# Attention and mixture of experts: the first shared pair among the last weighted sums, token rows added by TensorE

## The chip, the cores and the metric

One core of a Trainium2 chip runs one program: causal attention, a layer norm, a mixture of experts, a second layer norm. The metric is the device time of a launch in microseconds (us), lower is better.

## The reference, cut to what matters

```python
B, T, C = 2, 1024, 256          # 16 heads over 4 key/value heads, head size 16
x = layernorm(x + attention(x))                     # softmax, causal
scores = sigmoid(x @ gate_w.T) + gate_b             # 16 experts
weights, indices = top_k(scores, 4);  weights /= weights.sum(-1)
shared = silu(x @ w1s) * (x @ w3s) @ w2s            # hidden width 176
routed = sum over the 4 chosen e: weights[e] * (silu((x @ w1[e]) * (x @ w3[e])) @ w2[e])
out = layernorm(x + shared + routed)
```

## The kernel before

A Python planner, `plan()`, makes one list `SEQ` for the attention, and every engine runs its share of it in this order, held together by semaphores. Its last items for a group of heads are the weighted sums (`pv`), their copy out of PSUM (`evac`), and the norm (`norm`, TensorE transposes and VectorE divides). The eight `scat` items on POOL each write 128 rows of a finished quarter of the tokens to DRAM, sorted by expert (`xs_scratch`), for each of the four choices.

The last quarter of the tokens (`LATE`) is finished inside the expert loop: its transposes, output projection, layer norm, gate, route (top 4, `hit`, `pick`, shares), rank (`slotu`: the slot of each row in `xs_scratch`), and the list of row tiles per expert. `SLOTS` gives each step a place (i, half) in iteration i of the loop. `BI`, the first free slot of each expert, is the first thing that the list makes.

The expert loop has 48 pairs of two 128-row tiles: shared pairs 0 to 5, 40 routed pairs (numbers 6 to 45 of the loop, n = 0 to 39), shared pairs 46 and 47. Iteration i, from -2 on, does on TensorE: `rows_back(i+2)` (4 transposes into psX), `up(i+1)` (12 matmuls into psH), a late step, `gated_back(i)` (4 transposes into psG), `down(i-1)` (10 matmuls into psY), a late step. ScalarE casts the high parts (xh, gh), copies h, takes the tanh, and scales one routed tile; VectorE makes the low parts (xl, gl), z, the gated product w, scales the other routed tile, matches the routed rows to their expert (eqs), and writes the sum of a shared pair and its token rows (L1550, two operations). Routed matmuls take weights in a high and a low part; the last seven units (`LASTU`) are cast by ScalarE (L1293) and completed by VectorE (L1582) within the loop, at the iterations of `LAST_AT`.

POOL, behind the late norms: eight of the 16 scatters of the last quarter, `choose(0)` to `choose(2)` (destination rows of a routed pair), and then for each routed pair n `choose(n+3)`, `send(n)` (two indirect DMAs to `y_scratch`) and one of the other eight scatters. SyncE's queue loads the routed rows of pair n (two DMAs of 128x268 floats) into one of three buffers; from n = 3 on it waits for `choose(n-3)` and for `rows_back` of that pair. `pads(e)` fills the end of two experts' regions: one register load of `BI` and two DMAs of 128x268 floats from `padrow`. Pair n = 16 is the first that reads the last quarter's rows and waits for all scatters and pads.

Of the kernel before, what the change touches and what calls it, by code (L numbers as in the profile page):

```python
# [445 lines left out]
def rows_steps():  # L446
# [7 lines left out]
    steps += [[("gate", b, q)], [("route", b, q)], [("rank", b, q)], [("list", 1)]]  # L454
# [3 lines left out]
SEQ = plan()  # L458
# [4 lines left out]
SLOTS = dict(zip([(i, second) for i in range(-2, 3) for second in range(2)][:9] + [(3, 0), (4, 0)], STEPS_LATE))  # L463
# [14 lines left out]
PV_NO, EVAC_NO = count("pv"), count("evac")  # L478
PROJ_NO, CP_NO, LN_NO = count("proj"), count("cp"), count("ln")
# [5 lines left out]
LAST_AT = {0: LASTU[0:2], 1: LASTU[2:4], 3: LASTU[4:6], 4: LASTU[6:]}  # L485
# [12 lines left out]
def attention_moe(nc, x, wq_w, wq_b, wk_w, wk_b, wv_w, wv_b, cp_w, cp_b, gate_w, gate_b,  # L498
# [6 lines left out]
    with ctx:  # L505
# [17 lines left out]
        ident = sb("ident", [P, P])  # L523
        ident_b = sb("ident_b", [P, P], BF16)
# [133 lines left out]
        psR2 = pb("psR2", [P, HALF], F32, moe)  # L658
        psY = pb("psY", [P, 2, HALF], F32, moe)
# [37 lines left out]
        s_slot = sem("s_slot")  # L697
        s_scat = [sem(f"s_scat{i}") for i in range(GROUPS)]
# [12 lines left out]
        s_pad = sem("s_pad")  # L711
        s_xs = [sem(f"s_xs{i}") for i in range(NXS)]
# [63 lines left out]
        def _(sp):  # L776
# [119 lines left out]

            sp.wait_ge(s_pv, len(PV_NO))
            for u in LASTU[0:4]:
                load_weights(u)
# [20 lines left out]
            for n in range(NRP):  # L920
# [14 lines left out]
                if 0 <= n - NXS + 1 < NE // 2:  # L935
                    pads(2 * (n - NXS + 1))
# [17 lines left out]
        def _(pool):  # L954
# [148 lines left out]
        def _(act):  # L1103
# [118 lines left out]
            for item in SEQ:  # L1222
                run(item)

# [36 lines left out]
            def scaled(m):  # L1261

                if shared(m):
                    return
# [8 lines left out]

            act.wait_ge(s_pv, len(PV_NO))
            for i in range(-2, NPAIR + 2):
                if i - 2 >= 0:
                    scaled(i - 2)
                if i + 2 < NPAIR:
                    split_rows(i + 2)
# [24 lines left out]
        def _(dve):  # L1304
# [11 lines left out]
            nc.vector.memset(nu[:, :], 0.0)  # L1316
            def run(item):
# [8 lines left out]

# [102 lines left out]
                elif kind == "rank":  # L1429
# [11 lines left out]
                    if item[1] == B - 1:  # L1441
                        tile_list(item)
# [14 lines left out]
            def tile_list(item):  # L1457
# [4 lines left out]
                if rest_of:  # L1462
                    nc.vector.tensor_copy(BI[:, :], base[0:1, :]).then_inc(s_bi, 1)
# [491 lines left out]
```

## Time and profile before

| | |
|---|---|
| runs | 614.89, 617.48, 624.1 us; median 617.48 us |
| profiled execution | 617.51 us, span 615.8 us |
| mean granted TensorE clock | 0.956 |
| busy share of the span | PE 90%, VectorE 71%, ScalarE 57%, POOL 49% |
| chain that ended last | PE 58%, VectorE 12%, POOL 7%, issue 7%, DMA 6%, ScalarE 5% |
| DMA | 64.97 MB, mean 106 GB/s |

The busy shares are means over stages. Attention ends near 349 us, the loop's first six shared pairs and the last quarter's gate, route and rank fill 349 to 395 us, and the routed pairs run to 575 us. A row of the timeline gives start, duration, engine, line, operation and tiles, and in brackets the idle time before and what ended it; times count from the span's start. A row of the chain of waits gives start, duration and what ran, or "issue", where the engine waited for nothing that the profile shows.

### The profile page before, as it was taken

How to read it: one execution, taken by the hardware profiler on the slowest of the kernel's cores; microseconds unless marked ns; L12 is line 12 of the kernel's file. 1: busy time of each engine (PE TensorE's matmuls, PEld its weight loads, DVE VectorE, ACT ScalarE, POOL GpSimd, SP SyncE). 2: the span in 40 equal slices, each digit the busy share in tenths (PEclk: the TensorE clock that was granted, in tenths of full speed). 3: DMA queues.
4: the chain of work that ended last, by engine and by line, in shares of the span. 5: the costliest groups of instructions: out<-in, count | busy, mean ns of one | idle time of the engine just before them, and what ended most of it. 6: DMA issues, size and time to landing. Idle time of an engine off the chain costs nothing.

```text
span 615.8 us, 12327 instructions
## 1 busy us (share of the span) xinstructions
PE 553.4 (90%) x3799; PEld 363.2 (59%) x3799; DVE 436.1 (71%) x1109; ACT 353.0 (57%) x791; POOL 304.4 (49%) x479
## 2 busy tenths in 40 slices
PE   8989999999978999999988788699889999999771
PEld 4646433444433255344522378699779999999550
DVE  2478989899966199999860178876667777777583
ACT  3434877767636787866677365355446555555132
POOL 4142467212371364445747520647777777776231
PEclk9989999999998599999989699799999999999996
DMA  5851682502220823101202421355444433441493
GB/s 142 158 97 17 128 236 70 81 8 47 67 99 19 170 32 69 47 2 56 90 27 98 139 71 55 109 170 170 132 141 134 127 111 118 123 129 48 167 409 108
DMA packets 53744, 64.97 MB, mean 106 GB/s; under 512 B 8124, under 2 KB 47439, under 8 KB 53681
## 3 DMA queue, kind: packets, MB, share of 16 engines
q1 hardware_dynamic: 45952, 46.45, 29.4%
q0 software_dynamic: 7104, 17.60, 8.1%
q8 instruction: 33, 0.54, 0.4%
q14 instruction: 31, 0.25, 0.1%
q10 hardware_dynamic: 624, 0.13, 0.1%
HBM read 32.49 MB, written 25.76 MB: 95 GB/s over the span
## 4 chain that ended last, share of the span: by engine, by line
PE 58%; DVE 12%; POOL 7%; issue 7%; DMA 6%; ACT 5%; another core or an unknown queue 2%; SPq 1%; POOLq 0%; ACTq 0%; DVEq 0%
PE psH L1855 12%; PE psO L1664 8%; PE psT L1649 8%; PE psS L1679 8%; DVE MX L1358 4%; POOL xs_scratch L1001 3%; PE psS L1741 3%; PE psX L1823 3%; PE psG L1866 3%; ACT prob L1122 2%; DMA wA_raw<-in_L_ffn_w_routed_dram 2%; PE psS L1684 2%; DMA y_scratch<-ys,dst 2%; PE psY L1878 1%
## 5 line engine op out<-in xcount | busy, mean ns | idle before, releaser
L1122 ACT ACTIVATE prob<-psT 128x512 f32<-128x512 f32 (+3 forms) x384 | 164.4, 497 | 74.1 <-PE psT L1649 64.4
L1358 DVE TENSOR_REDUCE MX<-psS 128x1 f32<-128x512 f32 (+3 forms) x344 | 182.5, 596 | 17.7 <-remote 6.4
L1649 PE MATMUL psT<-QS,KS 98*128 98x512 bf16 (+3 forms) x384 | 107.5, 339 | 10.5 <-ACT prob L1122 5.0
L1679 PE MATMUL psS<-KS,QS 96*128 96x512 bf16 (+3 forms) x384 | 107.2, 331 | 4.2 <-issue 3.3
L1082 POOL DMA_INDIRECT y_scratch<-ys,dst x80 | 81.2, 1015 | 37.1 <-POOL dst L1075 19.5
L1001 POOL DMA_INDIRECT xs_scratch<-x1row,slotu x64 | 63.5, 992 | 57.9 <-DVE slotu L1440 40.6
L1664 PE MATMUL psO<-prob,V 128*32 128x512 f32 (+3 forms) x768 | 87.2, 529 | 3.0 <-POOL prob L1030 2.9
L1855 PE MATMUL psH<-wU,xh 128*128 (+1 forms) x384 | 81.6, 334 | 1.0 <-issue 0.7
L1030 POOL TENSOR_SCALAR_AFFINE_SELECT prob<-prob 128x512 f32<-128x512 f32 x64 | 40.9, 641 | 81.1 <-ACT prob L1122 80.8
L1649 PEld LDWEIGHTS psT<-QS,KS 98*128 98x128 bf16 x384 | 34.8, 99 | 68.3 <-ACT prob L1122 41.5
L1679 PEld LDWEIGHTS psS<-KS,QS 96*128 96x128 bf16 x384 | 35.8, 98 | 50.2 <-DVE MX L1358 22.7
L1855 PEld LDWEIGHTS psH<-wU,xh 128*128 128x128 f32 x384 | 62.1, 189 | 2.7 <-issue 2.3
L1239 ACT COPY h<-psH 128x352 f32<-128x352 f32 x48 | 21.7, 453 | 56.7 <-PE psH L1855 53.0
L1684 PE MATMUL psS<-mask_b,ident_b 128*128 128x128 bf16 x256 | 53.5, 223 | 0.0
L1507 DVE TENSOR_TENSOR z<-h,psH 128x352 f32<-128x352 f32 x48 | 25.0, 520 | 35.0 <-ACT h L1239 31.2
L1855 PE MATMUL psH<-wU,xl 128*128 (+1 forms) x192 | 46.5, 323 | 0.0
L1499 DVE TENSOR_TENSOR xl<-psX,xh 128x512 fp32r<-128x512 f32 x48 | 32.9, 685 | 9.1 <-ACT xh L1231 7.3
L1866 PE MATMUL psG<-ident,w 128*128 128x128 f32 x192 | 29.5, 277 | 7.3 <-DVE w L1520 7.3
L1527 DVE TENSOR_TENSOR gl<-psG,gh 128x512 fp32r<-128x512 f32 x48 | 33.1, 690 | 2.6 <-ACT gh L1259 2.6
L1259 ACT CAST gh<-psG 128x512 fp32r<-128x512 f32 x48 | 28.3, 590 | 11.0 <-issue 5.6
L1231 ACT CAST xh<-psX 128x512 fp32r<-128x512 f32 x48 | 27.9, 581 | 11.1 <-PE psX L1823 8.2
L1855 PEld LDWEIGHTS psH<-wU,xl 128*128 128x128 f32 x192 | 33.6, 188 | 0.0
(255 smaller groups left out, 995.2 us busy)
## 6 DMA issues: line engine op xcount, KB each, us to landing
xs<-xs_scratch SPq DMA_DIRECT2D x80, 134.0 KB
y<-y_scratch SPq DMA_DIRECT2D x16, 512.0 KB, 10.8
QS<-qp SPq DMA_DIRECT2D x48, 128.0 KB, 4.2
wU_raw<-in_L_ffn_w_routed_dram SPq DMA_DIRECT2D x32, 176.0 KB, 3.3
xs_scratch<-padrow SPq DMA_DIRECT2D x1, 2144.0 KB
xs_scratch<-padrow SPq DMA_DIRECT2D x16, 134.0 KB
x1row<-in_L_attn_x_dram SPq DMA_DIRECT2D x4, 512.0 KB, 6.6
out_dram<-x1row SPq DMA_DIRECT2D x8, 256.0 KB, 3.9
```

The source lines that it names most:

```text
L1001: nc.gpsimd.indirect_dma_start(xs_dram, bass.IndirectOffsetOnAxis(ap=slotu[:, h, i, k:k + 1], axis=0), x1row[:, tile_of(b, q * TH + i), :] ...
L1030: nc.gpsimd.affine_select(out=blk, in_=blk, compare_op=ALU.is_ge, fill=0.0, base=0, pattern=[[0, G], [1, P]], channel_multiplier=-1).then_ ...
L1082: nc.gpsimd.indirect_dma_start(y4_dram, bass.IndirectOffsetOnAxis(ap=dst[:, n % NSEL, t:t + 1], axis=0), ys[:, n % NYS, t, :], None, bound ...
L1122: nc.scalar.activation(prob[:, step % NPROB, h, 0:HALF - c0], ps[:, 0:HALF - c0], ACT.Exp).then_inc(s_Tfree, 1)
L1358: nc.vector.tensor_reduce(out=MX[:, c0 // HALF, heads[0]:heads[-1] + 1, i - TH * q], in_=src, op=ALU.max, axis=AX_X).then_inc(s_Sfree, 1)
L1527: nc.vector.tensor_tensor(gl[:, m % 2, :, :, :], psG[:, :, :, :], gh[:, m % 2, :, :, :].bitcast(F32), ALU.subtract).then_inc(s_gl, 1)
L1649: mm(ps[:, 0:HALF - c0], KS[b][:, g, j * P:(j + 1) * P], QS[:, QAT[(k // 2) % NSLOT], g % 2 * G + h, c0:HALF], start=True, stop=True).then ...
L1664: last = mm(psO[32 * h:32 * h + 32, c0:HALF], V[b][:, j, g, :], prob[:, (PV_NO[item] - 1) % NPROB, h, 0:HALF - c0], start=(n == 0), stop=( ...
L1679: last = mm(ps[:, e * dist:e * dist + cols], QS[0:ROWS, QAT[(k // 2) % NSLOT], g % 2 * G + h, (i - TH * q) * P:(i - TH * q + 1) * P], KS[b ...
L1684: last = mm(ps[:, d:d + P], ident_b[:, :], mask_b[:, :], start=False, stop=True)
L1855: last = mm(psH[:, t, 0:2 * HID], a[:, m % 2, t, k, :], wU[:, e, n, k, :], start=((a, k, n) == parts[0]), stop=((a, k, n) == parts[-1]))
L1866: last = nc.tensor.transpose(psG[:, t, n, :], w_[:, t, n * P:(n + 1) * P], ident[:, :])
```

## The change

- **Token rows by TensorE.** `ident2` is twice the identity. In a shared pair `down` adds, per tile, one more matmul, ident2 times the token rows, to psY (16 in all, over eight pairs). ScalarE writes 0.5 psY to the token rows (two operations, behind the scatters of that quarter). VectorE's two operations per shared pair are gone.
- **Pair 0 pulled forward.** `rows_back(0)` stands ahead of the last weighted sum, `up(0)` ahead of the last norm, `rows_back(1)` behind it; their casts and low parts move with them. The PSUM banks are dealt out in another order.
- **Four scatters** move from the last attention steps to POOL's late list.
- **Late steps.** Route and tile list are cut into smaller steps (route, hits, shares; counts, tiles), each with a half-iteration of its own: rank stays in iteration 3, BI moves to iteration 4 and the list's last step from iteration 4 to 5.
- **Late weights.** The first three loads of LASTU wait for an earlier step; the casts start in iteration -1 in place of 0; the low parts of the last three go to POOL.
- **Pads.** All 16 pad DMAs are issued behind the load of n = 2 and ahead of that of n = 3.
- **Scatters and choose.** Of the first eight scatters, two stand ahead of `choose(0)`, three ahead of each of the next two.

```diff
-    steps += [[("gate", b, q)], [("route", b, q)], [("rank", b, q)], [("list", 1)]]
+    steps += [[("gate", b, q)], [("route", b, q)], [("hits", b, q)], [("shares", b, q)], [("rank", b, q)],
...
+              [("counts", 1)], [("tiles", 1)], [("list", 1)]]
...
+def scatters_last(seq):
+    first = seq.index(("st", NK - 1, 5, 0))
+    late = [item for item in seq[first:] if item[0] == "scat"]
+    return [item for n, item in enumerate(seq) if n < first or item[0] != "scat"], late
+SEQ, SCAT_LATE = scatters_last(plan())
+LAST_PV, LAST_EVAC, LAST_NORM = [[i for i in SEQ if i[0] == kind][-1] for kind in ("pv", "evac", "norm")]
+LAST_ST = [i for i in SEQ if i[0] == "st"][-1]
...
-SLOTS = dict(zip([(i, second) for i in range(-2, 3) for second in range(2)][:9] + [(3, 0), (4, 0)], STEPS_LATE))
+SLOTS = dict(zip([(i, second) for i in range(-2, 6) for second in range(2)], STEPS_LATE))
...
+def last_pv(slot):
+    return max(n for n in PV_NO.values() if (n - 1) % NPROB == slot)
...
-LAST_AT = {0: LASTU[0:2], 1: LASTU[2:4], 3: LASTU[4:6], 4: LASTU[6:]}
+LAST_AT = {-1: LASTU[0:2], 0: LASTU[2:4], 1: LASTU[4:5], 2: LASTU[5:]}
+LOW_DVE = 4
...
+        psR2 = pb("psR2", [P, HALF], F32, moe)
+        psY = pb("psY", [P, 2, HALF], F32, moe)
...
+            sp.wait_ge(s_T, T_NO[LAST_ST])
+            for u in LASTU[0:3]:
+                load_weights(u)
             sp.wait_ge(s_pv, len(PV_NO))
-            for u in LASTU[0:4]:
-                load_weights(u)
+            load_weights(LASTU[3])
...
-                if 0 <= n - NXS + 1 < NE // 2:
-                    pads(2 * (n - NXS + 1))
+                if n == NXS - 1:
+                    for e0 in range(0, NE, 2):
+                        pads(e0)
...
+            left = list(SCAT_LATE)
             for item in LATE:
                 run(item)
+                if item[0] == "cp" and left:
+                    run(left.pop(0))
+            for item in left:
+                run(item)
+            for n, u in list(enumerate(LASTU))[LOW_DVE:]:
+                hi, lo, raw = weight_part(u)
+                pool.wait_ge(s_whi2, n + 1)
+                nc.gpsimd.tensor_tensor(lo, raw, hi.bitcast(F32), ALU.subtract).then_inc(s_wlo2p, 1)
...
-            for n in range(NSCAT):
-                scatter_rows(B - 1, NHALF - 1, n)
             for n in range(AHEAD):
+                for k in range(n * NSCAT // AHEAD, (n + 1) * NSCAT // AHEAD):
+                    scatter_rows(B - 1, NHALF - 1, k)
...
+                    n = shared_pair(m)
+                    act.wait_ge(s_down, m + 1)
+                    act.wait_ge(s_scat[2 * n // TH], 16 * TH * TOPK)
+                    for t, done in enumerate((s_y0, s_y1)):
+                        nc.scalar.activation(x1[:, 2 * n + t, :], psY[:, t, 0:C], ACT.Identity, scale=0.5).then_inc(done, 1)
...
+            for item in SEQ:
+                if item == LAST_EVAC:
+                    act.wait_ge(s_pv, last_pv(0))
+                    split_rows(0)
+                run(item)
...
+                if 0 < i + 2 < NPAIR:
...
+            def route_hits(tiles):
...
+            def route_shares(tiles):
...
+                    dve.wait_ge(s_const, MASKS)
+                    nc.vector.tensor_scalar(ident2[:, :], ident[:, :], 2.0, None, ALU.mult).then_inc(s_twice, 1)
...
-                    link(nc.vector.tensor_copy(idf, idx[:, :, 0:TOPK]))
...
+                    link(nc.vector.tensor_copy(x1row[:, tiles, ID], idx[:, :, 0:TOPK]))
+                    if item not in LATE:
+                        route_hits(tiles)
+                        route_shares(tiles)
+                elif kind in ("hits", "shares"):
+                    _, b, q = item
+                    t0 = tile_of(b, q * TH)
+                    (route_hits if kind == "hits" else route_shares)(slice(t0, t0 + TH))
+                elif kind == "counts":
+                    tile_counts(True)
+                elif kind == "tiles":
+                    tile_rows(True)
...
+                    if item[1] == B - 1 and item not in LATE:
+                        dve.wait_ge(s_Sfree, S_NO[item])
+                        tile_counts(False)
+                        tile_rows(False)
...
+            def tile_counts(rest_of):
                 if rest_of:
+                    dve.wait_ge(s_Sfree, S_NO[("rank", B - 1, NHALF - 1)])
...
+            def tile_rows(rest_of):
...
+                if shared(m):
+                    return
...
-                    n = shared_pair(m)
-                    if n == 0 or n >= EARLY:
-                        for h in range(GROUPS - 1 if n == 0 else GROUPS):
-                            dve.wait_ge(s_scat[h], 16 * TH * TOPK)
-                    for t, s in enumerate((s_y0, s_y1)):
-                        row = x1[:, 2 * n + t, :]
-                        nc.vector.scalar_tensor_tensor(out=row, in0=psY[:, t, 0:C], scalar=0.5, in1=row,
-                                                       op0=ALU.mult, op1=ALU.add).then_inc(s, 1)
-                    return
...
+            for item in SEQ:
+                if item == LAST_NORM:
+                    dve.wait_ge(s_pv, last_pv(1))
+                    low_rows(0)
+                run(item)
...
+                    if u not in LASTU[0:LOW_DVE]:
+                        continue
...
+                if m == 0:
+                    pe.wait_ge(s_twice, 1)
...
-                    last = mm(psY[:, t, 0:C], gl[:, j, t, 1, :], wB[:, e, :], start=False, stop=True)
+                    last = mm(psY[:, t, 0:C], gl[:, j, t, 1, :], wB[:, e, :], start=False, stop=not shared(m))
+                    if shared(m):
+                        last = mm(psY[:, t, 0:C], ident2[:, :], x1[:, 2 * shared_pair(m) + t, :], start=False, stop=True)
...
+            for item in SEQ:
+                if item == LAST_PV:
+                    pe.wait_ge(s_Tfree, BEFORE_LATE["T"])
+                    rows_back(0)
+                if item == LAST_NORM:
+                    up(0)
+                run(item)
+            rows_back(1)
+            pe.wait_ge(s_Sfree, BEFORE_LATE["S"])
+            pe.wait_ge(s_evac, NK)
```

On TensorE, around the last weighted sums (psO) and the last norm (psS from O), before; psX is `rows_back`, psR from y the late transposes:

```order
L1664 MATMUL psO<-prob,V_143 32x128 [waits s_diag]
L1664 MATMUL psO<-prob,V_143 32x128 x3
L1695 MATMUL psS<-ident,O 128x128 [waits s_evac,s_Sfree]
L1695 MATMUL psS<-ident,O 128x128 x3
L1823 MATMUL psX<-ident,x1row 128x128 [waits s_evac,s_x1,s_Tfree,s_Sfree]
L1823 MATMUL psX<-ident,x1row 128x128 x3
L1759 MATMUL psR<-ident,y_145 128x128 [waits s_Sfree,s_Tfree]
L1759 MATMUL psR<-ident,y_145 128x128
L1759 MATMUL psR<-ident,y_145 128x128 [waits s_Sfree,s_Tfree]
L1759 MATMUL psR<-ident,y_145 128x128
L1765 MATMUL psR<-cpT,yT 128x256 [waits s_Tfree,s_Sfree]
L1765 MATMUL psR<-cpT,yT 128x256
```
and with the change:

```order
L1876 MATMUL psX<-ident,x1row 128x128 [waits s_x1,s_Tfree]
L1876 MATMUL psX<-ident,x1row 128x128 x3
L1723 MATMUL psO<-prob,V_144 32x128 [waits s_diag]
L1723 MATMUL psO<-prob,V_144 32x128 x3
L1909 MATMUL psH<-wU,xh 128x352 [waits s_xl,s_wlob,s_wlo]
L1909 MATMUL psH<-wU,xh 128x352 x3
L1909 MATMUL psH<-wU,xl 128x352 x2
L1909 MATMUL psH<-wU,xh 128x352 x4
L1909 MATMUL psH<-wU,xl 128x352 x2
L1754 MATMUL psS<-ident,O 128x128 [waits s_evac,s_Sfree]
L1754 MATMUL psS<-ident,O 128x128 x3
L1876 MATMUL psX<-ident,x1row 128x128 [waits s_x1,s_xl]
```
`rows_back(0)` (the first four psX) moved ahead of the last weighted sum, the 12 matmuls of `up(0)` ahead of the norm, and `rows_back(1)` ahead of the late transposes of y, which come next.

On SyncE, from the load of n = 2 (first DMA row) to that of n = 3, before:

```order
L934 ISA
L934 DMA xs<-xs_scratch 128x268
L909 TENSOR_LOAD BI [waits s_bi]
L913 ISA
L913 DMA xs_scratch<-padrow 128x268
L913 ISA
L913 DMA xs_scratch<-padrow 128x268
L934 ISA [waits s_sel,s_xT]
L934 DMA xs<-xs_scratch 128x268
L934 ISA
L934 DMA xs<-xs_scratch 128x268
```
and with the change, the last of eight groups of pads and the load of n = 3:

```order
L932 TENSOR_LOAD BI
L936 ISA
L936 DMA xs_scratch<-padrow 128x268
L936 ISA
L936 DMA xs_scratch<-padrow 128x268
L957 ISA [waits s_sel,s_xT]
L957 DMA xs<-xs_scratch 128x268
L957 ISA
L957 DMA xs<-xs_scratch 128x268
```
Seven more such groups of one register load and two DMAs, the first of which waits for BI, now stand ahead of the load of n = 3 in place of behind later loads.

On VectorE, around BI, before:

```order
L1434 TENSOR_TENSOR slotf<-psR,base 128x64 [waits s_S]
L1436 TENSOR_TENSOR base<-psR,base 128x16 [waits s_dve]
L1437 TENSOR_TENSOR hit<-hit,slotf 128x256
L1439 TENSOR_REDUCE slots<-hit 128x16 [waits s_dve]
L1440 CAST slotu<-slots 128x16 [waits s_dve]
L1463 CAST BI<-base 1x16 [waits s_Sfree]
L1464 SCALAR_TENSOR_TENSOR slotf<-base,regb 128x16
```
and with the change:

```order
L1496 TENSOR_TENSOR hit<-hit,slotf 128x256
L1498 TENSOR_REDUCE slots<-hit 128x16 [waits s_dve]
L1499 CAST slotu<-slots 128x16 [waits s_dve]
L1576 SCALAR_TENSOR_TENSOR w<-t,z 128x2x128 [waits s_gT,s_z,s_tanh]
L1579 SCALAR_TENSOR_TENSOR w<-t,z 128x2x48 x2
L1558 TENSOR_TENSOR xl<-psX,xh 128x512 [waits s_xh]
L1595 TENSOR_TENSOR eqs<-xs,E_b 128x8 [waits s_xs0,s_Sfree]
L1566 TENSOR_TENSOR z<-h_105,psH 128x352 [waits s_g,s_h1]
L1522 CAST BI<-base 1x16 [waits s_Sfree]
L1523 SCALAR_TENSOR_TENSOR slotf<-base,regb 128x16
```
BI now stands behind w, xl, eqs and z of an iteration of the loop.

## Rows read from the trace of the kernel before

**Rows 1.** windows of the span: each engine's busy time, clock, DMA
```profile
core 0: us, PE busy (x) PEld busy (x) DVE busy (x) ACT busy (x) POOL busy (x), PEclk, DMA share, GB/s
346.50:354.00 7.50, 5.27 (x19) 4.04 (x20) 1.58 (x4) 1.82 (x4) 1.87 (x3) 0.54 0.75 211
402.00:405.00 3.00, 3.00 (x25) 3.00 (x24) 2.77 (x8) 1.78 (x4) 0.48 (x3) 1.00 0.71 188
416.00:460.00 44.00, 38.15 (x269) 35.52 (x268) 28.20 (x75) 20.79 (x45) 32.13 (x61) 1.00 0.45 144
```

**Rows 2.** chain of work that ended last, in order of time
```profile
346.49 0.85 issue
...
349.24 1.13 PE psX L1823 x4
...
354.35 1.94 PE psH L1855 x12
...
455.15 0.33 SPq L934
...
459.27 0.63 PE psX L1823 x4
```

**Rows 3.** TensorE's timeline, from the last norm to the fourth routed pair
```profile
350.14 0.63 PE L1759 MATMUL psR<-ident,y 128*128 128x128 f32 x2
...
390.66 1.12 PE L1866 MATMUL psG<-ident,w 128*128 128x128 f32 x4 [2.30 <-DVE w L1520]
...
393.70 1.06 PE L1823 MATMUL psX<-ident,xs 128*128 128x128 f32 x4
...
397.47 0.60 PE L1866 MATMUL psG<-ident,w 128*128 128x128 f32 x4
...
399.09 0.60 PE L1823 MATMUL psX<-ident,xs 128*128 128x128 f32 x4
...
403.09 0.60 PE L1823 MATMUL psX<-ident,xs 128*128 128x128 f32 x4
```

**Rows 4.** ScalarE's timeline, the second pair of late weight casts
```profile
370.52 1.45 ACT L1293 CAST wU<-wU_raw 128x704 fp32r<-128x704 f32 x2
```

**Rows 5.** VectorE's timeline from the gate logits to the tile list
```profile
372.51 0.23 DVE L1399 COPY lg<-psR 128x64 f32<-128x64 f32 x1 [1.56 <-PE psR L1780]
372.66 1.68 DVE L1582 TENSOR_TENSOR wU<-wU_raw,wU 128x704 fp32r<-128x704 f32 x2
374.26 0.42 DVE L1517 SCALAR_TENSOR_TENSOR w<-t,z 128x256 f32<-128x256 f32 x1
...
374.93 0.75 DVE L1550 SCALAR_TENSOR_TENSOR x1row<-psY,x1row 128x256 f32<-128x256 f32 x2
...
376.19 0.51 DVE L1507 TENSOR_TENSOR z<-h,psH 128x352 f32<-128x352 f32 x1
...
383.93 0.17 DVE L1440 CAST slotu<-slots 128x16 uint32<-128x16 f32 x1
384.02 0.16 DVE L1463 CAST BI<-base 1x16 int32<-1x16 f32 x1
...
387.64 0.68 DVE L1527 TENSOR_TENSOR gl<-psG,gh 128x512 fp32r<-128x512 f32 x1
```

**Rows 6.** SyncE's queue in the timeline
```profile
384.84 0.91 SPq L913 DMA_DIRECT2D xs_scratch<-padrow  x2
396.58 1.81 SPq L934 DMA_DIRECT2D xs<-xs_scratch  x2
...
402.53 0.90 SPq L913 DMA_DIRECT2D xs_scratch<-padrow  x2
403.66 0.89 SPq L934 DMA_DIRECT2D xs<-xs_scratch  x2
```

**Rows 7.** POOL's timeline, the first row sent
```profile
408.62 1.06 POOL L1082 DMA_INDIRECT y_scratch<-ys,dst  x1 [1.98 <-DVE ys L1557]
```

**Rows 8.** groups by line, TensorE, in the final sums
```profile
L1906 PE MATMUL psX<-y,ident 128*128 128x256 f32 x8 | 2.0, 392 | 0.3 <-DMA y<-y_scratch 0.3
```

More of the change, by code:

```diff
@@ L523, in attention_moe @@
         ident = sb("ident", [P, P])
+        ident2 = sb("ident2", [P, P])
         ident_b = sb("ident_b", [P, P], BF16)
@@ L1220, in run @@
                         nc.scalar.copy(hi, raw).then_inc(s_whi, 1)
-            for item in SEQ:
-                run(item)
             def split_rows(m):
@@ L1316, in _ @@
             nc.vector.memset(nu[:, :], 0.0)
+            def route_hits(tiles):
+                idf = x1row[:, tiles, ID]
+                link(nc.vector.tensor_tensor(
+                    hit[:, :, :, :], iota_b[:, :].unsqueeze(1).unsqueeze(1).to_broadcast([P, TH, TOPK, NE]),
+                    idf.unsqueeze(3).to_broadcast([P, TH, TOPK, NE]), ALU.is_equal))
+                with nc.allow_low_precision("0 or 1 and their sums below 2, exact in bf16"):
+                    nc.vector.tensor_reduce(out=pick[:, :, :], in_=hit[:, :, :, :].rearrange("p i k e -> p i e k"),
+                                            op=ALU.add, axis=AX_X).then_inc(s_pick, 1)
+            def route_shares(tiles):
+                link(nc.vector.tensor_reduce(out=tsum[:, :, 0], in_=top[:, :, 0:TOPK], op=ALU.add, axis=AX_X))
+                link(nc.vector.reciprocal(trec[:, :, :], tsum[:, :, :]))
+                nc.vector.scalar_tensor_tensor(out=x1row[:, tiles, WT], in0=top[:, :, 0:TOPK], scalar=0.5,
+                                               in1=trec[:, :, :].to_broadcast([P, TH, TOPK]), op0=ALU.mult, op1=ALU.mult)
             def run(item):
@@ L1415, in run @@
                     link(last)
-                    idf = x1row[:, tiles, ID]
-                    link(nc.vector.tensor_copy(idf, idx[:, :, 0:TOPK]))
-                    link(nc.vector.tensor_tensor(
-                        hit[:, :, :, :], iota_b[:, :].unsqueeze(1).unsqueeze(1).to_broadcast([P, TH, TOPK, NE]),
-                        idf.unsqueeze(3).to_broadcast([P, TH, TOPK, NE]), ALU.is_equal))
-                    with nc.allow_low_precision("0 or 1 and their sums below 2, exact in bf16"):
-                        nc.vector.tensor_reduce(out=pick[:, :, :], in_=hit[:, :, :, :].rearrange("p i k e -> p i e k"),
-                                                op=ALU.add, axis=AX_X).then_inc(s_pick, 1)
-                    link(nc.vector.tensor_reduce(out=tsum[:, :, 0], in_=top[:, :, 0:TOPK], op=ALU.add, axis=AX_X))
-                    link(nc.vector.reciprocal(trec[:, :, :], tsum[:, :, :]))
-                    nc.vector.scalar_tensor_tensor(out=x1row[:, tiles, WT], in0=top[:, :, 0:TOPK], scalar=0.5,
-                                                   in1=trec[:, :, :].to_broadcast([P, TH, TOPK]), op0=ALU.mult, op1=ALU.mult)
+                    link(nc.vector.tensor_copy(x1row[:, tiles, ID], idx[:, :, 0:TOPK]))
[10 more added lines that the diff above has]
+                    tile_rows(True)
                 elif kind == "rank":
@@ L1492, in tile_list @@
                     link(nc.vector.tensor_tensor(du[:, :], nu[:, 1:NE + 1], nu[:, 0:NE], ALU.subtract))
-            for item in SEQ:
-                run(item)
             def low_rows(m):
@@ L1799, in run @@
                     last.then_inc(s_S, 1)
-            for item in SEQ:
-                run(item)
-            pe.wait_ge(s_Sfree, BEFORE_LATE["S"])
-            pe.wait_ge(s_Tfree, BEFORE_LATE["T"])
-            pe.wait_ge(s_evac, NK)
             experts = {}
@@ L1837, in up @@
                     pe.wait_ge(s_wlob, len(BORDER))
-                    pe.wait_ge(s_wlo2, len(LASTU))
+                    pe.wait_ge(s_wlo2, LOW_DVE)
+                    pe.wait_ge(s_wlo2p, len(LASTU) - LOW_DVE)
                     pe.wait_ge(s_Sfree, S_NO[("list", 0)])
```

18 lines of the change are left out of this document (5 added, 13 removed).

## The prediction

> **What bounds the kernel now.** I read the windows first, then the chain of waits, then each engine's timeline between the last weighted sums and the first sent rows, since all the edits but one lie there. The windows show three regimes. Around the last norm TensorE is busy 5.27 of 7.5 us at a granted clock of 0.54, so mostly at 1.2 GHz: the stage is bound by hand-overs between engines [rows 1]. From 416 to 460 us the clock is full, but TensorE is busy only 38.15 of 44 us; POOL is busy 32.13, not counting what lies between its DMA issues, and its rhythm of choose, two sends and one scatter sets the pace [rows 1]. Between the two, TensorE steps through the pairs at its own pace: `rows_back` of pair 8 starts at 399.09 and that of pair 9 (routed pair 3) at 403.09, 4.0 us per pair with no wait [rows 3]. The first rows are sent at 408.62, 5.5 us after the latter [rows 3, 7], and all that follows hangs on this send. So the question is when `rows_back(9)` runs with the change, and at what clock the pairs behind it run. It needs the load of n = 3, which in the profile starts at 396.58 [rows 6] and is there in time.
>
> **The change, part by part.**
>
> *Pair 0 ahead of the last norm.* `up(0)` takes 1.94 us at the full clock [rows 2]. At the half clock that `rows_back(0)` had (1.13 us for four transposes that elsewhere take 0.60 [rows 2, 3]) it would take twice that, 3.9 us. It stands ahead of the norm, where the chain shows 0.85 us in which TensorE did nothing [rows 2]. `rows_back(1)` only takes the place that `rows_back(0)` leaves behind the norm. The late transposes, at 350.14 before [rows 3], thus slip by 1.94 - 0.85 = 1.1 us at least and by 3.9 - 0.85 = 3.05 at most. I take +2.0, since TensorE has less idle time there and may hold part of its clock: 352.1.
>
> *From there to the gate logits* it took 22.4 us (350.14 to 372.51 [rows 3, 5]). `rows_back(1)` and `up(0)` leave this stretch: 0.60 + 1.94 = 2.5 us. The second pair of weight casts enters it, 1.45 us on ScalarE [rows 4] and then half of 1.68 us on VectorE until the first wait ends [rows 5]; of these 2.3 us I count 1.2, as both engines idle between late steps (bounds 0 and 2.3). 22.4 - 2.5 + 1.2 = 21.1, so the logits come at 373.2.
>
> *From the logits to the slots* (372.51 to 383.93, 11.4 us [rows 5]) VectorE loses the low parts of a weight pair (1.68) and the two token-row sums of a pair, 0.75 together, 2 x 0.75 = 1.5 for the two pairs in the stretch [rows 5]. The split route adds a low part gl (0.68 [rows 5]) and makes rank wait for one more `up` on TensorE: 1.6 us, between nothing and the 1.94 of an `up` [rows 2]. 11.4 - 1.7 - 1.5 + 0.7 + 1.6 = 10.5: slots at 383.7.
>
> *BI.* It followed the slots at once, 384.02 to 384.18 [rows 5]. Now w (374.26 to 374.93, 0.67), xl (the size of gl, 0.68), a small match and z (0.51) stand between them [rows 5], and a wait for h: +2.2, so BI is written at about 386.0, 1.8 us later, though slots are not.
>
> *Pads.* This is the term that sets the sum. Before, two pads stood between two loads. Now 16 stand ahead of the load of n = 3. The first pads started 384.84 - 384.18 = 0.66 us behind BI, a register load and its way; two pads take 0.90, and the next load starts 403.66 - 403.43 = 0.23 behind them [rows 5, 6]. Eight groups give 386.0 + 8 x (0.66 + 0.90) = 398.5, and the load starts at 398.7 in place of 396.58. From the first of two load DMAs to the transposes that use them it took 459.27 - 455.15 = 4.1 us elsewhere [rows 2]: `rows_back(9)` at 402.8, against 403.09. To this comes crowding. Pads and the first scatters move 24 x 137 KB (128 x 268 floats) = 3.3 MB in 12.5 us, 263 GB/s. The window with pads and loads shows 188 GB/s at a DMA share of 0.71 [rows 1], so 265 GB/s when full: just enough. I add 0.6 us (0 to 4.9, see the rivals): 403.4, +0.3.
>
> *TensorE's clock.* Without these loads TensorE would be early. BI and the tile list took 387.64 - 384.02 = 3.6 us [rows 5]; with them, another gl and another w behind BI, w of pair 5 ends near 391.2. From `gated_back` to the next `rows_back` it is 399.09 - 397.47 = 1.6 us [rows 3] and 0.5 for the added matmuls (below): 393.3 for `rows_back(8)`, and 4.0 + 0.5 later, at 397.8, TensorE arrives at `rows_back(9)`. It idles 5.6 us there. After 2.30 us of idle time the transposes of psG took 1.12 in place of 0.60, and from psG to psX it took 393.70 - 390.66 = 3.04 in place of 1.62 [rows 3], the level of 1.2 GHz; with 1.06 in place of 0.60 for psX this is 1.9 us lost, and I take +2.0 (0 if the clock holds).
>
> *The added matmuls.* The nearest row, an identity times 128x256 floats, has 2.0 us for 8 [rows 8]: 0.25 each, 0.5 per shared pair. Those of the first six pairs lie within the 5.6 us that TensorE waits anyway; without that cover they would cost 3.0 us. Those of the last two lie beside the final sends and gathers. What VectorE sheds, 0.75 per pair, is worth nothing for the same reason but for the stretch above. ScalarE's two writes stand in its queue ahead of a pair's xh and, at about 0.9 us per pair, fit into its idle time.
>
> *The rest.* Four scatters out of the attention, the earlier weight loads and the new bank order: 0, as the engine that loses work there does not set the end; at best the earlier weights save what I counted for the casts. POOL's low parts (three of them) stand ahead of scatters that nothing waits for before pair n = 16. `choose(0)` comes earlier, behind two scatters in place of eight, but the load behind it waits for the pads. Without pads between later loads POOL's stage may run a little faster (0 to -0.5); I count 0.
>
> **Sum.** `rows_back(9)` +0.3, clock +2.0: +2.3, to which I add 0.1 for making ident2. The profiled execution took 617.51 us, practically the median of 617.48: 617.5 + 2.4 = 619.9 us.
>
> **Rivals.**
>
> *The pads do not bind* (0.2). If BI comes by 380.5, or the pad groups issue in 7 us rather than 12.5, the rows are there when TensorE arrives at 397.8. Then `rows_back(9)` moves from 403.09 to 397.8, 5.3 us earlier, no wait lowers the clock, and all that follows moves along: 617.5 - 5.3 = 612.2 us. For it speaks that the register load may overlap the previous DMAs: back to back, two pads in 0.90 us give 8 x 0.90 = 7.2 us. Against it, the row before shows 0.66 us ahead of each register-loaded group. This is the case on the other side: it decides where the load of n = 3 starts before about 396.
>
> *The load waits behind the pads' bytes* (0.13). At the 188 GB/s that the window with pads and loads really moved [rows 1], 3.3 MB take 17.5 us in place of 12.5: +4.9 beyond the issue time, in place of my 0.6, so 619.9 + 4.3 = 624.2 us. The Trainium skill, "DMA: Bandwidth & Descriptors", section "Queues, rings and completion order", says that all DMAs issued by SyncE run on one row of rings and that each ring's descriptors are taken in order. By that rule the load of n = 3 would start only when the pads' descriptors are consumed, which gives this time if they drain slowly; no run here shows a load behind 16 pads.
>
> *The clock holds* (0.12). The wait exists, but TensorE gets its full clock back at once, or the wait is short: 619.9 - 2.0 = 617.9 us, no change.
>
> **How the numbers follow.** My forecast has 0.55: 619.9 us, its own range 618 to 622. The rivals lie at 612.2, 617.9 and 624.2. The unknown prices (late transposes 1.1 to 3.05, casts 0 to 2.3, crowding, POOL 0 to -0.5) move each by 1 to 2 us, and the runs before span 614.9 to 624.1. The range 611.5 to 624.5 takes in all but the outer tails. A measurement of this kernel can tell about 2%, 12.3 us, from no change: faster means under 605.1, slower over 629.8. No case reaches either; I leave 0.03 for a gain in which pads and POOL both help, 0.04 for slower, where crowding also hits the scatters and sends: 0.93 for the same.
>
> **What would show it.** In the profile after: the late transposes near 352, logits near 373, slots near 383.7, BI near 386; eight groups of pads 1.56 us apart and the load of n = 3 near 398.7; a wait of TensorE of some 5 us for xs ahead of `rows_back(9)`, transposes of about 1.1 us behind it; the first send near 411. It would be wrong where the load starts before 396, where TensorE does not wait for it, or where the first send moves but the end doesn't.

## The result and the profile after

The changed kernel takes 628.32 us (median of 10 runs, 623.63 to 636.18) against 619.31 us before (10 runs): the ratio is 1.014, interval 1.010 to 1.018. Each ratio in this document is estimated from the fast runs alone, leaving out executions in a slower state, and can differ by up to 0.4% from the quotient of the medians, which are over all runs. The changed kernel is slower by about 9 us, outside the range of 611.5 to 624.5. The profiled execution took 627.27 us, its span is 625.5 against 615.8 us.

The attention ends at another time in each execution: the last weighted sums end between 343 and 351 us in the profiles of this study, also where the code ahead of them is the same. So I count the stages from that end. This table is worked out from the timelines' rows (start of the named work; the first column is the end of the last weighted sums); each entry is the distance to the entry before it, but for the last three.

| us | last sum | late transposes | logits | slots | BI | `rows_back(9)` | first send | last sum to send | send to end | span |
|---|---|---|---|---|---|---|---|---|---|---|
| before | 346.5 | +3.7 | +22.4 | +11.4 | +0.1 | +19.1 | +5.5 | 62.1 | 207.2 | 615.8 |
| after | 345.0 | +6.1 | +24.4 | +13.9 | +2.2 | +18.6 | +7.5 | 72.5 | 208.0 | 625.5 |

Of the 9.7 us by which the span grew, 10.4 lie between the last sums and the first send, 0.8 behind it, and -1.5 ahead. The stretch that the prediction spoke of holds all of it. In the chain of waits of the changed kernel (start, duration, what ran) the last pad, the load of n = 3 and the transposes follow each other:

```profile
406.50 0.33 SPq L936
...
407.07 0.35 SPq L957
...
407.60 2.35 DMA xs<-xs_scratch
...
410.08 1.08 PE psX L1876 x4
```

TensorE's timeline of the changed kernel answers to [rows 3]:

```profile
351.08 0.41 PE L1818 MATMUL psR<-ident,y 128*128 128x128 f32 x2 [0.46 <-DVE y L1443]
...
369.41 0.69 PE L1920 MATMUL psG<-ident,w 128*128 128x128 f32 x4 [2.64 <-DVE w L1579]
...
373.53 1.85 PE L1839 MATMUL psR<-gwT,x1T 128*128 128x16 f32 x16
...
410.08 1.08 PE L1876 MATMUL psX<-ident,xs 128*128 128x128 f32 x4 [6.00 <-DMA xs<-xs_scratch]
...
414.40 0.60 PE L1920 MATMUL psG<-ident,w 128*128 128x128 f32 x4
...
416.02 0.60 PE L1876 MATMUL psX<-ident,xs 128*128 128x128 f32 x4
```

TensorE comes to `rows_back(9)` at 404.1, waits 6.0 us for the rows of n = 3, and does the transposes and up behind them at half speed: from 410.08 to the next psG at 414.40 it takes 4.32 us, where the kernel before took 405.46 - 403.09 = 2.37, by [rows 3] and this row of its timeline:

```profile
405.46 0.60 PE L1866 MATMUL psG<-ident,w 128*128 128x128 f32 x4
```

The load had left SyncE only at 407.07, in place of 396.58 [rows 6]. Behind psG the clock is full again: from psG to the next psX it takes 416.02 - 414.40 = 1.62 us, as before [rows 3]. The windows answer to [rows 1], with the same columns: the granted clock around the last norm is 0.81 in place of 0.54, with `up(0)` on TensorE there, and only 0.69 from 405 to 416 us, where it was 1.00 before.

```profile
346.50:354.00 7.50, 6.22 (x31) 5.37 (x31) 1.30 (x4) 1.86 (x5) 0.00 (x0) 0.81 0.30 89
405.00:416.00 11.00, 5.92 (x30) 5.92 (x31) 1.61 (x4) 1.76 (x4) 0.83 (x4) 0.69 0.50 148
```

VectorE's timeline of the changed kernel answers to [rows 5]:

```profile
375.43 0.22 DVE L1459 COPY lg<-psR 128x64 f32<-128x64 f32 x1 [3.98 <-PE psR L1839]
...
380.25 1.63 DVE L1476 CAST x1row<-idx 128x16 f32<-128x16 uint32 x1
381.92 0.69 DVE L1586 TENSOR_TENSOR gl<-psG,gh 128x512 fp32r<-128x512 f32 x1
382.52 1.25 DVE L1361 TENSOR_TENSOR hit<-iota_b,x1row 128x256 f32<-128x256 f32 x1
...
389.30 0.18 DVE L1499 CAST slotu<-slots 128x16 uint32<-128x16 f32 x1
...
391.48 0.15 DVE L1522 CAST BI<-base 1x16 int32<-1x16 f32 x1
```

POOL's to [rows 7], with two of its low parts:

```profile
380.15 3.35 POOL L1094 TENSOR_TENSOR wU<-wU_raw,wU 128x704 fp32r<-128x704 f32 x2 [6.60 <-ACT wU L1334]
...
417.54 1.04 POOL L1115 DMA_INDIRECT y_scratch<-ys,dst  x1 [3.79 <-DVE ys L1608]
```

And SyncE's to [rows 6] (the load of n = 3 follows at 407.07, as the chain shows):

```profile
392.52 14.31 SPq L936 DMA_DIRECT2D xs_scratch<-padrow  x16
```

BI is written at 391.5, 7.5 us later than before. Two of VectorE's operations are far longer than they were: the copy of the indices 1.63 us (0.18 before) and hit 1.25 (0.42). They end at 381.88 and 383.77, each just behind one of POOL's two low parts: the second of these starts at 381.81, as the first ends, and ends at 383.50. Between them the low part gl, which reads PSUM, takes its usual 0.69 us. The 16 pads take 14.3 us on SyncE. The two operations in VectorE's timeline before:

```profile
378.03 0.18 DVE L1417 CAST x1row<-idx 128x16 f32<-128x16 uint32 x1
378.24 0.42 DVE L1418 TENSOR_TENSOR hit<-iota_b,x1row 128x256 f32<-128x256 f32 x1
```

### The profile page after: what moved, and what is told of

It is laid out like the page before. It is cut to its first block, busy times and chain, and to the rows that moved or that the text cites. A ratio compares the mean times of both kernels' runs of the same rounds, so it can differ in the third digit from the quotient of the medians.

```text
span 625.5 us, 12399 instructions
## 1 busy us (share of the span) xinstructions
PE 560.3 (90%) x3831; PEld 372.9 (60%) x3831; DVE 430.6 (69%) x1091; ACT 360.0 (58%) x807; POOL 311.0 (50%) x482
## 4 chain that ended last, share of the span: by engine, by line
PE 64%; DVE 10%; issue 6%; ACT 6%; POOL 5%; DMA 4%; SPq 3%; ACTq 0%; POOLq 0%; DVEq 0%
PE psH L1909 12%; PE psO L1723 10%; PE psT L1708 9%; PE psS L1738 8%; PE psG L1920 3%; PE psX L1876 3%; PE psS L1800 3%; ACT prob L1155 3%; DVE MX L1418 3%; DMA wA_raw<-in_L_ffn_w_routed_dram 2%; PE psS L1743 2%; POOL xs_scratch L1025 2%; PE psY L1934 1%; PE psY L1936 1%; PE psY L1938 1%
## 5 line engine op out<-in xcount | busy, mean ns | idle before, releaser
L1418 DVE TENSOR_REDUCE MX<-psS 128x1 f32<-128x512 f32 (+3 forms) x344 | 182.7, 596 | 17.5 <-PE psS L1738 6.0
L1909 PE MATMUL psH<-wU,xh 128*128 (+1 forms) x384 | 85.2, 345 | 1.3 <-DVE xl L1558 1.0
L1708 PEld LDWEIGHTS psT<-QS,KS 98*128 98x128 bf16 x384 | 34.7, 99 | 67.4 <-ACT prob L1155 37.6
L1909 PEld LDWEIGHTS psH<-wU,xh 128*128 128x128 f32 x384 | 65.1, 197 | 2.7 <-issue 2.4
L1909 PE MATMUL psH<-wU,xl 128*128 (+1 forms) x192 | 48.4, 335 | 0.0
L1909 PEld LDWEIGHTS psH<-wU,xl 128*128 128x128 f32 x192 | 35.4, 199 | 0.0
L1934 PE MATMUL psY<-wA,gh 128*128 (+1 forms) x96 | 33.3, 347 | 0.8 <-ACT x1row L1298 0.8
```

Source lines behind the costliest of these rows:

```text
L1418: nc.vector.tensor_reduce(out=MX[:, c0 // HALF, heads[0]:heads[-1] + 1, i - TH * q], in_=src, op=ALU.max, axis=AX_X).then_inc(s_Sfree, 1)
L1708: mm(ps[:, 0:HALF - c0], KS[b][:, g, j * P:(j + 1) * P], QS[:, QAT[(k // 2) % NSLOT], g % 2 * G + h, c0:HALF], start=True, stop=True).then ...
L1909: last = mm(psH[:, t, 0:2 * HID], a[:, m % 2, t, k, :], wU[:, e, n, k, :], start=((a, k, n) == parts[0]), stop=((a, k, n) == parts[-1]))
L1934: mm(psY[:, t, 0:C], gh[:, j, t, 0, :], wA[:, e, 0, :], start=True, stop=False)
```

## The experiments

The ratio is to the kernel before, timed beside each run. There were three groups of runs, each on another chip, and the kernel before had a median of 620.01 us in the first (the runs with spread pads, bunched pads, earlier casts and early BI), 625.46 in the second (both edits, pair 0, token rows on VectorE, twelve scatters) and 621.59 in the third; the changed kernel itself was timed ahead of them, beside 619.31. So across groups only ratios can be compared, and that assumes that all kernels change from chip to chip as the kernel before does, which no run shows. Stage figures are worked out as in the table above, each from one profiled execution.

**Pads spread.** The changed kernel, pads two per load as before.

```diff
-                if n == NXS - 1:
-                    for e0 in range(0, NE, 2):
-                        pads(e0)
+                if 0 <= n - NXS + 1 < NE // 2:
+                    pads(2 * (n - NXS + 1))
```

> The changed kernel with the pads issued two per load again, as in the kernel before; nothing else. Theory A (the end hangs on the load of n = 3, held up behind 16 pads): the load leaves SyncE about 3 us behind BI, TensorE reaches rows_back of pair 9 at 404.1 us without its wait of 6.0 us and at the full clock, the first row is sent near 409.6 in place of 417.5, and the time falls by about 8 us, to within 3 us of the kernel before. Rival B (the time went in the late stage, at the half clock of the first down and in the stalled route; the pads only lie beside it): the time stays 7 to 10 us above the kernel before.

Measured: 622.88 us, ratio 1.0055 (1.002 to 1.009), against 1.014 for the whole change. TensorE's timeline shows the gate and, with no wait, `rows_back(9)`:

```profile
375.54 3.43 PE L1838 MATMUL psR<-gwT,x1T 128*128 128x16 f32 x16
...
411.04 0.60 PE L1875 MATMUL psX<-ident,xs 128*128 128x128 f32 x4
```

POOL's shows the first send 5.5 us behind that, as before:

```profile
416.56 1.04 POOL L1114 DMA_INDIRECT y_scratch<-ys,dst  x1 [2.23 <-DVE ys L1607]
```

The last sum to the first send takes 67.6 us in place of 72.5. The wait is gone, as theory A said, but of the 8 us that it expected only some 5 came: the bunch of pads costs about 5 of the 9 us. What is left, 5.5 us over the 62.1 of before in this profile, is not the pads, so rival B has a part too. The profiled execution took 625.20 us, 2.3 above the median of its kernel; it ran the gate at half speed (3.43 us for what takes 1.85 at the full clock) and what came behind it.

**Pads bunched in the kernel before.** The reverse of that edit, alone.

> The kernel before with one part of the change: all 16 pads between the loads of n = 2 and n = 3. Theory A: BI is written at 384.2 us there, the pads take 14.3 us as measured in the changed kernel, the load leaves at 399.2 and its rows are used 3.0 us later, at 402.2, just ahead of the 403.1 at which TensorE comes: no more than 1 us of difference. Rival C (the bunch itself costs, by its bytes or by slowing the scatters beside it): 3 us or more above the kernel before, with scatters further apart than 1.28 us.

Measured: ratio 1.0046 (1.001 to 1.008). SyncE's timeline:

```profile
384.13 15.81 SPq L913 DMA_DIRECT2D xs_scratch<-padrow  x16
400.18 20.59 SPq L934 DMA_DIRECT2D xs<-xs_scratch  x12
```

And TensorE's, at `rows_back(9)`:

```profile
403.37 0.63 PE L1824 MATMUL psX<-ident,xs 128*128 128x128 f32 x4 [0.68 <-DMA xs<-xs_scratch]
```

The pads took 15.8 us, the load left at 400.2 and TensorE waited 0.7 us; the first send comes 1.5 us later, counted from the last sums. The scatters stand no further apart than before (the first and the eighth start 9.23 us apart in both). So the bunch alone costs something, 0.8 to 5.0 us by the interval, where I expected at most 1 and the rival 3 or more. In the traces it is much dearer where BI is late (a wait of 6.0 us and half speed behind it, against 0.7 us); in time the two prices, 0.46% here and 0.85% above, have overlapping intervals.

**Casts earlier.** The changed kernel with the casts of the last two late weights an iteration earlier.

```diff
-LAST_AT = {-1: LASTU[0:2], 0: LASTU[2:4], 1: LASTU[4:5], 2: LASTU[5:]}
+LAST_AT = {-1: LASTU[0:2], 0: LASTU[2:4], 1: LASTU[4:]}
```

> The changed kernel with the casts of the last two late weights one iteration earlier, so that POOL's low parts of them lie ahead of the route on VectorE and not beside it. Theory A with the route held up by POOL's low parts: the copy of the indices takes 0.2 us in place of 1.63 and hit 0.45 in place of 1.25, BI comes 2.2 us earlier, the load of n = 3 and the end too: about 2 us below the changed kernel, 7 above the kernel before. Rival D (the two operations are long for another reason, as a read of what a scatter holds): they stay long and the time does not move.

Measured in VectorE's timeline:

```profile
376.31 1.50 DVE L1576 SCALAR_TENSOR_TENSOR w<-t,z 128x256 f32<-128x256 f32 x1
...
381.00 0.17 DVE L1476 CAST x1row<-idx 128x16 f32<-128x16 uint32 x1
...
381.82 0.41 DVE L1361 TENSOR_TENSOR hit<-iota_b,x1row 128x256 f32<-128x256 f32 x1
...
389.96 0.15 DVE L1522 CAST BI<-base 1x16 int32<-1x16 f32 x1
```

Copy and hit have their old length, the logits to the slots take 11.6 us in place of 13.9, and the first send comes 2.2 us earlier from the last sums (70.3). That settles what held them up. POOL's three low parts now run from 372.6 to 377.5, and what meets them is the first operation of w, 1.50 us in place of 0.42. That costs nothing here: VectorE's wait for h behind it shrinks from 1.19 us to 0.40. The time does not show the gain: 629.88 us, ratio 1.019 (1.015 to 1.023). The 2 us below the changed kernel that I expected would be about 1.011, outside this interval, so in time the expectation was missed; the interval overlaps that of the changed kernel, and these are six runs in another group than its own.

**BI early.** The changed kernel, BI written right behind the slots.

```diff
+                    if item[1] == B - 1 and item in LATE:
+                        dve.wait_ge(s_Sfree, S_NO[item])
+                        nc.vector.tensor_copy(BI[:, :], base[0:1, :]).then_inc(s_bi, 1)
```

> The changed kernel with BI written right behind the slots, as in the kernel before, ahead of the next pair's w, xl, match and z. Theory A: BI 2.0 us earlier (389.6 in place of 391.6), pads, load and first send with it: about 2 us below the changed kernel. Rival B: nothing moves at the end, whatever BI does.

Measured: BI 0.1 us behind the slots in place of 2.2; load and `rows_back(9)` follow. From the logits to `rows_back(9)` it takes 32.2 us in place of 34.7, and TensorE waits 3.6 in place of 6.0, as its timeline shows:

```profile
404.33 0.67 PE L1876 MATMUL psX<-ident,xs 128*128 128x128 f32 x4 [3.61 <-DMA xs<-xs_scratch]
```

So the chain from BI (2.1 us earlier) over pads and load to `rows_back(9)` is about one for one in the trace. In time the run (ratio 1.0165, 1.011 to 1.022, four runs) can't be told from the changed kernel.

**Pads spread and casts earlier**, both edits.

> The run with the pads spread, and in addition the casts of the last two late weights one iteration earlier. If POOL's low parts hold up VectorE's route (1.63 and 1.25 us operations, 2.3 us in all), this time on the path since TensorE is not held by the load any more: 2 to 2.5 us below the run with spread pads, within 1 or 2 us of the kernel before; from the logits to the slots 2.3 us less. If the late stage has slack: no change from the run with spread pads.

Measured: 621.93 us, ratio 0.997 (0.993 to 1.001), so no longer slower than the kernel before: these two edits undo the loss, as far as ratios can be compared between chips. The logits to the slots take 11.6 us, the last sum to the first send 60.8, 1.3 less than before, in the fastest execution of the ten (616.33 us). By ratios it is 0.8% below the run with spread pads; but that run took 622.88 us on the first group's chip, 0.95 us more, and the rest of the 0.8% is that the kernel before was slower on this chip. So the share of the casts in time is not shown; the 2.3 us in the trace are.

**Pair 0 back behind the norm**, with spread pads (the loops of `SEQ` and the bounds of rows_back, up and their casts as in the kernel before).

> The run with the pads spread, and pair 0 back behind the last norm as in the kernel before. If up(0) ahead of the norm only delays the late transposes (351.1 in place of 350.1, measured from the last weighted sum 6.1 in place of 3.7 us) and wins nothing behind it: the stretch from the last weighted sum to the first send gets 1 to 2 us shorter and TensorE keeps its full clock through the first down, 3 us more. If the pull gains what leaves the stretch behind it (2.5 us): the time goes up by 1 to 2 us.

Measured: ratio 1.000 (0.995 to 1.006). The late transposes come 3.7 us behind the last sums again, in place of 4.8, but from them to the psG of pair 1 it takes 21.4 us in place of 18.3: by the trace the pull gains 2.0 us there. The time doesn't confirm it: the run with the pair put back has, if anything, the lower ratio (spread pads alone, in the first group, 1.0055, with overlapping intervals). So the pull's worth stays open. The first down runs at half speed here too (6.0 us from the psG of pair 1 to the logits), so the pull is not needed for that.

**Token rows on VectorE again**, with spread pads (VectorE's two operations back, no matmul by ident2).

> The run with the pads spread, and the token rows summed by VectorE again: 16 matmuls less, 0.86 us per shared pair on TensorE as the changed kernel shows, and two VectorE operations of 0.75 us per pair more. If TensorE's added work now lies on the path through the shared pairs (down of pairs 0 to 5 ahead of the pair-9 rows): 2 to 4 us shorter from the gate logits to the first send. If VectorE sets the pace there: 1.5 us longer, the two sums ahead of the slots.

Measured: ratio 1.001 (0.995 to 1.007); the last sum to the first send takes 67.6 us, as with spread pads alone. Neither expectation was met. That the 0.8 us that TensorE sheds per pair come back on VectorE is likely but not shown.

**Token rows by TensorE in the kernel before**, alone.

> The kernel before with one part of the change: TensorE adds the token rows (16 matmuls) and ScalarE writes the result of shared pairs. If the six early pairs' added matmuls (0.86 us per pair, as the changed kernel shows) lie under VectorE's work there, and VectorE's 0.75 us per pair come off its queue ahead of the slots: slots 0.6 to 1.5 us earlier, counted from the gate logits, the first send no later, the time within 1 us of the kernel before. If TensorE's work sets the pace: the first send 1 to 3 us later, counted from the last weighted sum.

Measured: 619.99 us, ratio 0.996 (0.992 to 0.999): no loss, a gain of at most 0.8%. Its profile was taken in an execution in which TensorE went to half speed at the psG of pair 1 and kept it to the next pair, so its stages (69.7 us from the last sums to the first send) don't bear on the edit, and the expected shift of the slots can't be read from it. TensorE's timeline:

```profile
369.31 1.11 PE L1867 MATMUL psG<-ident,w 128*128 128x128 f32 x4 [2.64 <-DVE w L1529]
...
374.06 3.43 PE L1781 MATMUL psR<-gwT,x1T 128*128 128x16 f32 x16
```

**Twelve scatters ahead of the first send, in the kernel before.** The first scatters stand between the choose, as in the change, and there are 12.

```diff
-NSCAT = 8
+NSCAT = 12
```

> The kernel before with one part of the change, the first scatters between the three choose, and 12 of the 16 scatters there in place of 8. From the first send on POOL has four scatters less of 1.3 us each: the sends run at 5.3 us for four pairs only, then at TensorE's 4.0. If POOL's work alone sets that stage: 4 to 5 us below the kernel before. If the 12 scatters and the choose delay the load of n = 3 or the first send: no gain.

Measured: 619.86 us against 625.46, ratio 0.992 (0.988 to 0.997). From the first send to the end it takes 202.2 us in place of 207.2: the 5.0 us that four scatters of 1.3 us cost the sends. The order alone does not give this: the changed kernel has it with eight scatters, and takes 208.0 us there. The load was not held up, and the first send comes only 1.0 us later behind BI.

**The two versions meant to beat both.** Spread pads, earlier casts and 12 scatters in the changed kernel; and the same with `LOW_DVE = 2` in place of 4, so that POOL makes five of the seven low parts.

> A version meant to beat both: the changed kernel with the pads spread, the casts of the last two late weights one iteration earlier, and 12 of the 16 scatters ahead of the first send. By the parts: up to the first send as the run with spread pads and earlier casts (60.8 us from the last weighted sum, 62.1 before), and behind it 5.0 us less, as the kernel before with 12 scatters showed (202.2 in place of 207.2 us): 5 to 6 us below the kernel before, ratio 0.990 to 0.992. If twelve scatters hold up choose(1) or choose(2) and so a load: the first send comes 1 to 3 us later and half of the gain is lost.

> The version above with the low parts of the second pair of late weights on POOL as well, which takes 1.7 us off VectorE ahead of the first gated product of pair 1. If VectorE alone decides there: the first down 1.5 us earlier, counted from the late transposes, and 1.5 us more off the time. If POOL's longer work beside VectorE stretches VectorE's operations on two SBUF operands, as in the changed kernel's route: what is won is lost again, and w or the index copy take over 1 us.

Measured: 616.33 us, ratio 0.992 (0.988 to 0.996), and 613.28 us, ratio 0.985 (0.980 to 0.990), against 621.59 us before. From the first send to the end they take 202.2 and 202.9 us. Both beat the two kernels; the two intervals overlap, so which is better is open. The twelve scatters do hold up the first send there: POOL ends choose(2) only at 406.0 in the first version, and the send comes 7.9 us behind `rows_back(9)` in place of 5.5, so that some 2.3 of the 5 us are given back. So the ratio came out as expected by the first case (0.990 to 0.992) although the second one happened: up to the first send it takes 64.0 us in place of the 60.8 counted on, in the fastest execution of the twelve (612.18 us). That the number was met is in part luck. In the second, TensorE's wait of 2.64 us ahead of the psG of pair 1 is gone, it keeps its full clock, and the logits come 20.0 us behind the late transposes in place of 24 to 25 in the other versions with the pull. But POOL's five low parts run from 368.9 to 377.5, and VectorE's gated product, all of whose operands are in SBUF, waits for them. TensorE's timeline of the second version at the psG of pair 1:

```profile
368.50 0.60 PE L1919 MATMUL psG<-ident,w 128*128 128x128 f32 x4
```

VectorE's, around the logits:

```profile
371.17 0.69 DVE L1585 TENSOR_TENSOR gl<-psG,gh 128x512 fp32r<-128x512 f32 x1
372.88 0.23 DVE L1458 COPY lg<-psR 128x64 f32<-128x64 f32 x1 [1.02 <-PE psR L1838]
373.02 1.24 DVE L1575 SCALAR_TENSOR_TENSOR w<-t,z 128x256 f32<-128x256 f32 x1
374.18 3.38 DVE L1578 SCALAR_TENSOR_TENSOR w<-t,z 128x96 f32<-128x96 f32 x2
```

And POOL's:

```profile
368.94 8.51 POOL L1093 TENSOR_TENSOR wU<-wU_raw,wU 128x704 fp32r<-128x704 f32 x5 [0.28 <-ACT wU L1333]
```

The three operations of w, 0.42 us for the first and 0.25 each for the other two otherwise, take 4.6 us together; gl, from PSUM and beside the same low parts, takes its usual 0.69. What was won comes back before the slots (15.4 us behind the logits), and the profile shows no gain over the first version up to the first send (63.9 and 64.0 us).

## Why the prediction was wrong

The mechanism that it named is there: BI behind another pair's work, 16 pads between BI and the load, a wait of 6.0 us of TensorE at `rows_back(9)`, and half speed behind it; with the pads spread, 0.85 of the 1.4% are gone. What failed is the size of the terms that lead to BI, and with it the sum and the range: the way to the logits was 3.25 us too short, the way from there to the slots 3.4, and the pads 2.9, of which the load gave 1.7 back.

| step | forecast | measured |
|---|---|---|
| last sums to late transposes | 5.6 (352.1) | 6.1 (351.08) |
| from them to the logits | 21.1 | 24.35 |
| logits to slots | 10.5 | 13.9 |
| slots to BI | 2.2 | 2.2 |
| BI to the load of n = 3 | 12.7 | 15.6 |
| load to `rows_back(9)` | 4.1 + 0.6 | 3.0 |
| TensorE's wait there | 5.6 | 6.0 |
| half clock behind it | 2.0 | 1.95 |
| last sums to first send | 64.5 ("near 411") | 72.5 (417.5) |

- **"From there to the gate logits"** missed by 3.25 us. Up to the psG of pair 1 it took 18.3 us, before 18.8: the pull took out 3.1 (21.4 with pair 0 back), and without it the stretch is 2.6 longer than before. I put that down to the second pair of weight casts, where I counted 1.2 and had 2.3 as the bound; no run takes the casts out alone. From that psG to the logits it took 6.0 us, before 3.6 [rows 5]: the added matmuls of pair 0 stand ahead of the gate (4.4 us in the version that kept the full clock, so 0.8), and TensorE fell to half speed in the first down (1.6). "Those of the first six pairs lie within the 5.6 us that TensorE waits anyway" was wrong for pair 0, since BI hangs on its gate.
- **"From the logits to the slots"** missed by 3.4 us. 2.3 of it are the two operations beside POOL's low parts, which the prediction had counted at nothing under "The rest": it asked who waits for POOL and not what POOL's work does to VectorE. The casts moved an iteration earlier took these 2.3 us away. The Trainium skill, "SBUF — State Buffer", section "Who interferes with whom", says that a VectorE instruction with two SBUF inputs contends with a GpSimd instruction that reads SBUF, and one in a two-port mode, which copies and casts can enter, with GpSimd; that in a two-port mode the one that issues first holds the shared ports for its whole instruction and the other blocks; and that one with at most one SBUF input outside those modes does not contend. The traces agree: 1.63 us in place of 0.18, 1.25 in place of 0.42, and 0.69 as usual for gl out of PSUM. Whether the copy of the indices was in such a mode they do not show. Of the other 1.1 us some 0.7 are waits: 0.21, 1.19 and 0.86 us in VectorE's timeline of that stretch, 2.3 together, where I counted 1.6.
- **"Pads"**: eight groups took 14.3 us in place of 12.5, about 1.8 each. I took the pace of pads with loads between them; sixteen in a row, beside the scatters, issue more slowly; which of the two slows them is open. Crowding behind the issue was not there: the load's rows were used 3.0 us after it left. The rival in which the load waits behind the pads' bytes fell. By the rule on rings (the Trainium skill, "DMA: Bandwidth & Descriptors", section "Queues, rings and completion order") a load waits for what stands ahead of it in its ring; with 3.0 us from issue to use, the trace shows that nothing much did. The rival in which the pads don't bind fell too, and so did the one in which the clock holds (1.95 us lost). The byte rival's 17.5 - 12.5 is 5.0 and not 4.9, which changes nothing.
- **"Pair 0 ahead of the last norm"**: 6.1 - 3.7 = 2.4 us against 2.0, within its bounds; 1.1 where TensorE had its full clock (the run with spread pads).
- The 2.0 us of **"TensorE's clock"** and the slots-to-BI term held to 0.1 us, the wait ahead of them to 0.4. The time stayed within 2% of before, as forecast, but it is surely slower, by 1.4%, and the range was too narrow: its upper end had no case in which BI itself is late, though every term ahead of it was a guess between bounds.

What runs show of the loss: the bunched pads behind a late BI (0.85% back when spread), and, with the earlier casts added, no loss any more. That POOL's low parts beside the route cost 2.3 us up to the slots is shown in the traces; their share in time is not told apart from the change of chip. What of the first down's half speed belongs to the change is open: it follows TensorE's wait of 2.64 us ahead of the psG of pair 1 in all eight profiles of the changed late stage that have this wait, also with pair 0 put back and with the token rows on VectorE, and in two of the four with the old one.

## What to carry to other kernels

When a DMA queue is given a block of work ahead of a load, add up the whole chain to the event that the block waits for: a bunch that made TensorE wait 0.7 us behind an early event made it wait 6.0 us behind a late one. When elementwise work is moved to POOL as an idle engine, look at what VectorE runs at that moment: here a copy, a comparison and gated products, all operands in SBUF, grew by 0.8 to 1.5 us each beside a POOL subtraction of 1.67 us, while work that reads PSUM kept its length. Put it beside such work, or where VectorE would wait anyway. And look at the engine that sets a long stage: four scatters moved ahead of POOL's sends took 0.8% off the kernel before.

## What was not expected of the hardware

- A VectorE cast of 128x16 took 1.63 us and a 128x256 operation 1.25 us beside POOL's subtraction of 1.67 us; gated products of 0.42 us took 1.24 and 1.50 us, and two of 0.25 us 3.38 together. It goes the other way too: POOL's sh, 0.26 us, took 1.12 at 360.4 us while VectorE subtracted a weight pair.
- TensorE's granted clock after a wait of the same length differs from execution to execution. Behind 2.65 us the kernel before kept its full clock in its profile (down and gate at full speed); with the same code up to there, the kernel with 12 scatters took 1.11 us for the transposes of psG that follow, in place of 0.66, and ran most of the first down at half speed.
- Two pads with a register load took 1.56 us between other loads and about 1.8 to 2.0 in a row of sixteen.
